# Experts: another order of search rounds, counts and low rows, and the down sums scaled by ScalarE

**Profiler page.** The page is one execution under the profiler, slowest core; times in us unless marked ns, Lnnn a source line. Parts: engine busy times, 40 slices in busy tenths (PEclk is TensorE's granted clock), DMA queues, the critical chain, the costliest instruction groups (busy, mean ns, idle before and its releaser), DMA issues. The chain is left out here.

```text
span 1818.6 us, 29431 instructions
## 1 busy us (share of the span) xinstructions
PE 1529.8 (84%) x10384; PEld 1093.4 (60%) x10384; DVE 1221.5 (67%) x3774; ACT 826.5 (45%) x1572; POOL 492.1 (27%) x453
## 2 busy tenths in 40 slices
PE   4268889999984889998899888988865888999997
PEld 2157778888873434454345444543344777888886
DVE  6756666567643877768877777786765666656762
ACT  2135445556531255544554345434514544555652
POOL 2014243444432012101211121112111424344552
PEclk9579999999996698898899889987877999999999
DMA  2814444465423243432343233323004444535552
GB/s 93 281 48 111 100 110 118 108 162 139 107 30 78 59 97 75 87 65 90 82 82 70 89 78 74 77 73 74 1 24 164 112 99 109 128 74 135 140 117 24
DMA packets 103184, 172.04 MB, mean 95 GB/s; under 512 B 11200, under 2 KB 83776, under 8 KB 99904
## 3 DMA queue, kind: packets, MB, share of 16 engines
q1 hardware_dynamic: 78464, 136.08, 27.3%
q0 software_dynamic: 24576, 34.10, 11.2%
HBM read 123.48 MB, written 50.59 MB: 96 GB/s over the span
## 5 line engine op out<-in xcount | busy, mean ns | idle before, releaser
L1680 ACT ACTIVATE expo_a<-bankB_a 128x1024 f32<-128x1024 f32 (+3 forms) x384 | 299.1, 810 | 310.3 <-PE bankB_a L1607 307.7
L974 DVE TENSOR_TENSOR h_lo<-act_f,h_hi 128x512 fp32r<-128x512 f32 x256 | 176.8, 690 | 295.7 <-ACT h_hi L934 295.4
L932 ACT ACTIVATE act_f<-up 128x512 f32<-128x512 f32 x256 | 153.3, 599 | 388.1 <-PE up L838 388.1
L1590 PE MATMUL bankA_a<-sk_a,sq_a 63*128 63x512 f32 (+3 forms) x768 | 252.8, 459 | 63.1 <-DVE first_top_a L1767 22.8
L855 PE MATMUL down<-w_hi,h_hi 128*128 128x256 f32 x1024 | 301.5, 294 | 0.0
L855 PE MATMUL down<-w_lo,h_hi 128*128 128x256 f32 x1024 | 292.6, 286 | 0.0
L855 PE MATMUL down<-w_hi,h_lo 128*128 128x256 f32 x1024 | 292.5, 286 | 0.0
L1590 PEld LDWEIGHTS bankA_a<-sk_a,sq_a 63*128 63x128 f32 x768 | 119.9, 207 | 248.3 <-DVE first_top_a L1767 102.1
L1515 POOL TENSOR_SCALAR_AFFINE_SELECT expo_a<-expo_a 128x512 f32<-128x512 f32 x128 | 82.0, 643 | 540.8 <-ACT expo_a L1680 540.8
L838 PE MATMUL up<-xs_hi,w_hi 128*128 128x512 f32 x512 | 207.0, 404 | 2.8 <-DVE xs_lo L952 2.8
L838 PE MATMUL up<-xs_lo,w_hi 128*128 128x512 f32 x512 | 205.4, 401 | 0.0
(11 more groups left out here) (193 smaller groups left out, 2347.8 us busy)
## 6 DMA issues: line engine op xcount, KB each, us to landing
w_in<-in_L_ffn_w_dram SPq DMA_DIRECT2D x60, 1024.0 KB, 5.9
table<-row_n SPq DMA_DIRECT2D x8, 1056.0 KB, 5.6
row_n<-x SPq DMA_DIRECT2D x8, 1024.0 KB, 10.0
sq_a<-q_rows SPq DMA_DIRECT2D x32, 256.0 KB, 5.3
sk_a<-k_rows SPq DMA_DIRECT2D x32, 256.0 KB, 7.4
xin<-in_L_attn_x_dram SPq DMA_DIRECT2D x4, 1024.0 KB, 9.4
q_rows<-qk_hi_a SPq DMA_DIRECT2D x16, 256.0 KB
q_rows<-qk_lo_a SPq DMA_DIRECT2D x16, 256.0 KB
```

The costliest lines, as they stand in the source:

```text
L932: act.activation(act_f[:, j % 2, :], up[:, j % 2, :], ACT.Gelu)
L974: dve.tensor_tensor(h_lo[:, k % HR, :], act_f[:, j % 2, :], h_hi[:, k % HR, :].bitcast(F32), ALU.subtract).then_inc(h_ready, 1)
L1590: pe.matmul(bankA[:, k, 0:k1 - k0], sq[rows, slot(g, b), h % 2, qt * P:(qt + 1) * P], sk[rows, slot(g, b), h % 2, k0:k1], start=True, stop ...
L1680: ringB.emptied(act.activation(ex[:, i % NX, p:G:2, 0:HALF - cols(i)], bankB[:, p, :, 0:HALF - cols(i)], ACT.Exp, scale=SCALE))
```

**Timings so far.**

- Time, median of 3 runs: 1817.58 us (1815.73 to 1824.1)
- Profiled execution, its own time: 1820.33 us
- Its span in the profile: 1818.6 us
- TensorE matmuls busy: 1529.8 us (84%)
- VectorE busy: 1221.5 us (67%)
- ScalarE busy: 826.5 us (45%)
- GpSimd busy: 492.1 us (27%)

**Reference program.**

```python
x = x + 0.5 * ffn(layernorm(x))
x = x + attn(layernorm(x))
x = x + 0.5 * ffn(layernorm(x))      # x is 4 x 1024 x 256, float32, the same weights in both

def ffn(x):                          # 8 experts, each takes the 256 tokens of a batch that it scores highest
    probs = softmax(einsum('BTC,CE->BTE', x, gate_w))
    top_p, top_idx = top_k(transpose(probs, (0, 2, 1)), 256)
    xin = take_along_axis(x[:, None], top_idx[..., None], axis=2)
    h = gelu(einsum('BElC,ECH->BElH', xin, w1))          # C 256, H 1024
    y = einsum('BElH,EHC->BElC', h, w2) * top_p[..., None]
    return zeros(B, T, C).at[b_idx, top_idx].add(y)
```

**Modification.** Rounds move from steps 1, 3, 5 of a unit to steps 1, 4, 6, and with them the counts from 0, 2, 4 to 0, 3, 5. The counts, ties and ranks come at the end of TensorE's step, behind the list, the turn and the down products. The hot masks of a unit are made in steps 0, 2, 3 and 5. VectorE does `rows_lo` directly behind `hidden_lo`, ahead of the round and the weight pieces, and ScalarE does `rows_hi` ahead of the weight pieces. `scale` moves from VectorE to ScalarE. GpSimd's `gate_rstd` in the first block moves two units later.

```diff
@@ -657,17 +657,17 @@
     AHEAD = 2
     HOTS, LISTS = {}, {}
     for v in range(AHEAD, U):
-        for j, span in enumerate([(0, 3), (3, 6), (6, 9), (9, 12), (12, 14), (14, 16)]):
+        for j, span in ((0, (0, 5)), (2, (5, 7)), (3, (7, 12)), (5, (12, 16))):
             HOTS[v - AHEAD, j] = (v,) + span
         LISTS[v - AHEAD, J - 1] = v
     TURN_AT = 5
 
     DOWNS = [[(1, 6)], [(1, 7)], [], [(0, 0)], [(0, 1)], [(0, 2)], [(0, 3), (0, 4)], [(0, 5)]]
 
-    ROUNDS = {(n // 3, 1 + 2 * (n % 3)): n for n in range(DIGITS)}
+    ROUNDS = {(n // 3, (1, 4, 6)[n % 3]): n for n in range(DIGITS)}
     COUNTS = {(u, j - 1): n for (u, j), n in ROUNDS.items()}
     DONE = DIGITS // 3
-    TIES, FILL, RANK, PLACE = ((DONE, j) for j in range(4))
+    TIES, FILL, RANK, PLACE = ((DONE, j) for j in (0, 1, 3, 4))
     FIRST_W1, FIRST_W2 = 5, 10
     SPLIT, STATS, NORM = E + 3, E + 4, E + 6
 
@@ -802,12 +802,12 @@
             for u in range(U):
                 if u + 1 < U:
                     gather(u + 1)
+                if entry is not None and u == STATS + 2:
+                    gate_rstd(entry.moments, pool, 0, c.power)
                 if u == 1 and copied is not None:
                     pool.wait_ge(c.acc_init, 16)
                 if u:
                     add(u - 1)
-                if entry is not None and u == STATS:
-                    gate_rstd(entry.moments, pool, 0, c.power)
             add(U - 1)
             pool.wait_ge(added[U % 2], dma_total(U - 2))
             if entry is None:
@@ -871,14 +871,6 @@
             for u in range(U):
                 for j in range(J):
                     multiply_up(u, j)
-                    if (u, j) in COUNTS:
-                        pe.wait_ge(r.index_ready, AHEAD + u)
-                        route_count(r, pe, 1, COUNTS[u, j], at).then_inc(r.counted, 1)
-                    if (u, j) == TIES:
-                        pe.wait_ge(r.index_ready, AHEAD + u)
-                        route_ties(r, pe, 1, at).then_inc(r.counted, 1)
-                    if (u, j) == RANK:
-                        route_rank(r, pe, 1, at).then_inc(r.counted, 1)
                     if (u, j) in LISTS:
                         if u <= DONE:
                             pe.wait_ge(r.tried, r.STAGES + (r.STAGES if u == DONE else 3 * (u + 1) + 1))
@@ -888,6 +880,14 @@
                     for before, k in DOWNS[j]:
                         if u >= before:
                             multiply_down(u - before, k)
+                    if (u, j) in COUNTS:
+                        pe.wait_ge(r.index_ready, AHEAD + u)
+                        route_count(r, pe, 1, COUNTS[u, j], at).then_inc(r.counted, 1)
+                    if (u, j) == TIES:
+                        pe.wait_ge(r.index_ready, AHEAD + u)
+                        route_ties(r, pe, 1, at).then_inc(r.counted, 1)
+                    if (u, j) == RANK:
+                        route_rank(r, pe, 1, at).then_inc(r.counted, 1)
             multiply_down(U - 1, J - 2)
             multiply_down(U - 1, J - 1)
 
@@ -917,6 +917,16 @@
                         act.wait_ge(down_done, Q * (u + 1))
                     else:
                         act.wait_ge(h_used, (J - 1) * u + j + 1)
+
+            def scale(u):
+
+                act.wait_ge(gained, u + 1)
+                if u >= 2:
+                    act.wait_ge(added[u % 2], dma_total(u - 2))
+                for q in range(Q):
+                    act.wait_ge(down_done, Q * u + q + 1)
+                    act.activation(y[u % 2][:, q, :], down[:, q, 0:C], ACT.Copy,
+                                   scale=gain[:, u % 2, q:q + 1]).then_inc(drained, 1)
 
             for w in (1, 2):
                 for j in range(J):
@@ -932,12 +942,15 @@
                     act.activation(act_f[:, j % 2, :], up[:, j % 2, :], ACT.Gelu)
                     wait_hidden_free(k)
                     up_ring.emptied(act.activation(h_hi[:, k % HR, :], up[:, j % 2, :], ACT.Gelu))
+                    if j == 1 and u:
+                        scale(u - 1)
+                    if u + 1 < U and j in (TURN_AT, TURN_AT + 1):
+                        rows_hi(u + 1, j - TURN_AT)
                     for n, w, m in PIECES.get((u, j), []):
                         weight_hi(n, w, m)
-                    if u + 1 < U and j in (TURN_AT, TURN_AT + 1):
-                        rows_hi(u + 1, j - TURN_AT)
                     if entry is not None and u == SPLIT:
                         entry_weight_hi(entry, act, j)
+            scale(U - 1)
 
         @block.vector
         def _(dve):
@@ -973,16 +986,6 @@
                 up_ring.wait_emptied(dve, k)
                 dve.tensor_tensor(h_lo[:, k % HR, :], act_f[:, j % 2, :], h_hi[:, k % HR, :].bitcast(F32),
                                   ALU.subtract).then_inc(h_ready, 1)
-
-            def scale(u):
-
-                dve.wait_ge(gained, u + 1)
-                if u >= 2:
-                    dve.wait_ge(added[u % 2], dma_total(u - 2))
-                for q in range(Q):
-                    dve.wait_ge(down_done, Q * u + q + 1)
-                    dve.tensor_scalar(y[u % 2][:, q, :], down[:, q, 0:C], gain[:, u % 2, q:q + 1], None,
-                                      ALU.mult).then_inc(drained, 1)
 
             if begun is None:
                 route_open(r, dve, chain, 0)
@@ -1019,8 +1022,10 @@
             for u in range(U):
                 for j in range(J):
                     hidden_lo(u, j)
-                    if j == 1 and u:
-                        scale(u - 1)
+                    if u + 1 < U and j in (TURN_AT, TURN_AT + 1):
+                        rows_lo(u + 1, j - TURN_AT)
+                        if j > TURN_AT:
+                            gains(u + 1)
                     if (u, j) in ROUNDS:
                         n = ROUNDS[u, j]
                         dve.wait_ge(r.counted, counts_before(1) + n + 1)
@@ -1043,10 +1048,6 @@
                     if (u, j) in LISTS:
                         dve.wait_ge(r.listed, LISTS[u, j] - listed_first + 1)
                         route_index(r, dve, LISTS[u, j], UNITS[LISTS[u, j]], at)
-                    if u + 1 < U and j in (TURN_AT, TURN_AT + 1):
-                        rows_lo(u + 1, j - TURN_AT)
-                        if j > TURN_AT:
-                            gains(u + 1)
                     if entry is not None:
                         if u == SPLIT + 1:
                             entry_weight_lo(entry, dve, j)
@@ -1056,7 +1057,6 @@
                             entry_moments(entry, dve, x1_chain)
                         if u == NORM:
                             entry_norm(entry, dve, j)
-            scale(U - 1)
 
 
 
```

**Forecast.** TensorE was taken to set the pace in the expert stages; per block 20 us of idle time and about 4 us of slow clock, at most 48 us in both, taken as 40, gave 1778 us, range 1758 to 1802.

**After the run.** Change in run time: -4.3%.

The changed kernel takes 1738.12 us (1737.17 to 1739.01, 4 runs), the kernel before 1816.65 us beside it: a ratio of 0.9567, 95% interval 0.9529 to 0.9605. That is 78.5 us less; forecast were 40 us less, with at most 48.

The account below looks back on a forecast made before the run.

Parts of the forecast that it names:

- at most 48: Expert stages, both blocks: upper limit of the gain in us, from 20 idle and about 4 of slow clock per block.
- both waits come from VectorE's order: Second block: TensorE waits 14.3 us for low rows, 11.2 us for tries, because VectorE does other work ahead of them.
- most of the 20 us of idle time per block: Units during the search: TensorE idle about 7.8 of each 60 us, about 20 us per block, mostly removed.
- ScalarE has room for the evictions: All 32 units: half-idle ScalarE takes four evictions; otherwise the next Gelu is held up, 53 us, 1871 us; slower 0.05.
- nothing to gain after the search: Units after the search: TensorE already full, busy 59.75 of 60 us at clock 1.00, so they give nothing.
- 8 us in both blocks for the low clock: Units during the search: granted clock 0.97 costs about 4 us per block, by an estimate, which the change would save.
- a part of the waits would stay: Expert stages: VectorE stays nearly full and in order, so some low-row wait survives; 40 us taken, at most 48.

**Why the gain was twice the one forecast.**

**The cause.** TensorE bounds the expert stages, and while the search ran it stood idle in every unit for data that VectorE wrote too late: tries of the search round and low rows. The new order of work is the main cause of the gain: with the scaling put back on VectorE and all of the order kept, the kernel took 1747.90 us, and units with rounds stayed at 24.8 us, where they took 30.4 us before and 24.8 us with the whole change (1738.12 us). Within the order, the new places of rounds, counts and hot masks alone took the kernel from 1818.04 to 1773.93 us and a unit with rounds to 26.2 us: 40.5 of the 73.8 us that the whole change gained in units 0 to 13 of both blocks. The scaling moved alone brought a unit to 28.4 us and the kernel to 1794.57, or 20.7 of the 73.8 us. The gains do not add: rounds and scaling both give the tries time, one by asking for them some 3 us later, the other by taking 1.65 us of evictions out from in front of them. With the rounds at their old steps and all else changed the kernel took 1760.02 us, with the low rows last and all else changed 1763.26 us; that gives up some 18 and 20 of the 73.8 us. No run moved the low rows alone, so which of the two matters more isn't shown.

**Right: where, by which mechanism, and how much idle time.** The forecast said that both waits come from VectorE's order and that most of the 20 us of idle time per block, 40 in both, would go. In units 0 to 4 of both blocks TensorE's idle time fell by 39.7 us, and in a unit with rounds from 3.84 us to none. It also held that ScalarE has room for the evictions: it is busy for 15.8 of 24.8 us, and with the scaling alone moved none of units 1 to 13 grew longer by more than 0.02 us.

**Wrong: nothing to gain after the search.** This is the largest miss. The forecast held that units after the search are full already and give nothing; they gave 18.3 us, by things left out. The first unit behind the search, with ties and rank, went from 28.4 to 26.1 us in the second block and from 29.9 to 26.1 us in the first, 6.0 us in all. The late units, read as full at 59.75 of 60 us, still waited up to 0.26 us for the low rows, and most went from 24.4 to 23.9 us, 5.3 us in all over units 6 to 13 of the second block and 6 to 11 of the first; with the low rows put back last they took 24.7 us. And in the first block GpSimd waited 16.1 us for the variance ahead of the gather for unit 14, so that TensorE waited 3.4 us for the rows, with a lower clock behind it: unit 13 took 29.2 us before, 23.9 after, and 29.06 with that one step put back. With unit 12, where TensorE waited 1.57 us for the low rows, that is 7.0 us.

**Wrong: what a wait costs beyond its idle time.** The forecast had one term for it, 8 us in both blocks for the low clock, from a window with a granted clock of 0.97. The busy time of TensorE in units 0 to 4 fell by 15.9 us. By an estimate some 5 of them are the 0.2 us of busy time that each of 25 waits added even where the granted clock was 1.00 (25.4 us busy with three waits, 24.8 with none), for which the forecast had no term; that leaves some 11 for the low clock. Behind one wait of 2.00 us, the next six up matmuls took 2.41 us where they otherwise take 1.39, and twelve down ones 2.11 in place of 1.52. The Trainium skill, "TensorE: Matmul & The Clock Gate", section "HAM oscillation — how this bites in real kernels", tells of a kernel whose waits for DMA between groups of matmuls send TensorE back to the slow clock, so that the next group starts slow; here the wait was for VectorE, and the 2.41 us behind it agree.

**Wrong: a part of the waits would stay.** The forecast took 8 of its 48 us off again for a VectorE that is nearly full. It was not full before the change either (41 of 60 us in the profile before); in a unit with rounds of the changed kernel it is busy for 19.3 of 24.8 us, and the idle time of TensorE is 0.0.

**The sum.** Forecast were 40 us of idle time and 8 of low clock, less 8. Measured are 39.7 us of idle time and 15.9 us of busy time in units 0 to 4, with nothing to take off, and 18.3 us in units 5 to 13. That makes, but for rounding, 73.8 of the 81.9 us by which the two profiled spans differ. Another 7.1 us lie between the last `index` of the first block and the first one for the second, nearly all in attention, which the change does not touch: its matmuls were busy for 8.3 us less at a granted clock of 0.87 in place of 0.86. This part is luck; why the clock differs from run to run there stays open. Without it the gain is still far more than the one forecast.

**What to carry to other kernels.**

When a bounding engine waits for a result that another engine writes in a fixed order, count the work between the request and the result, and move the request later or the result earlier before moving work to another engine: here the place was worth twice the move. Price such a wait by a unit's whole length against a full unit, not by the idle time alone: here 39.7 us of idle time came with 15.9 us of longer busy time. And look at every stage for waits that come once per block (a single late gather cost 5 us) and for short ones in units that look full (up to 0.5 us in a late unit).

**What the hardware showed that was not expected.**

The length of a wait did not decide alone whether the clock fell. In the kernel before, units 0 to 4 of both blocks, five of the eight waits of 2.00 us were followed by matmuls at 1.2 GHz (single up matmuls of 0.63 us where the same shape takes 0.39, or down ones of 0.41 in place of 0.28), and two of the eight waits of 1.84 or 1.85 us. With the scaling alone moved it was three of eight waits of 1.83 or 1.84 us. With the rounds alone moved, where units 1 to 4 have one wait of at most 1.21 us each, the clock read 1.00 in all of them. What else decides it stays open.

A wait also cost some 0.2 us of TensorE's busy time at a granted clock of 1.00: 25.4 us a unit with three waits, 25.1 with two, 25.0 with one, 24.8 with none. Four evictions of 128x256 with a scale per partition took 1.65 us on VectorE and 1.58 us on ScalarE, so ScalarE was no slower at it.
